# Attention with a running maximum: where the scans, a product, a clip and a rounding stand

**Trace summary.** How to read it: one execution, slowest core, us unless ns; L and a number is a source line. 1 busy time by engine, 2 the same in 40 slices (tenths; PEclk the granted TensorE clock), 3 DMA queues, 4 the chain that set the end, 5 groups by cost and what they waited for, 6 DMA issues and landing times.

```text
span 418.7 us, 4617 instructions
## 1 busy us (share of the span) xinstructions
PE 387.9 (93%) x1607; PEld 217.5 (52%) x1607; DVE 329.1 (79%) x673; ACT 191.1 (46%) x321; POOL 34.1 (8%) x48
## 2 busy tenths in 40 slices
PE   8784988899999999999999998999989999999994
PEld 3342656687966486354655453345535434443462
DVE  4899999998974996989998998698646871474575
ACT  3354669563156413636165464262057535235332
POOL 1123323211000000000000000000000000000002
PEclk9999899999999999999999999999999999999998
DMA  7400000040000000000000000000000000000001
GB/s 240 182 0 2 0 1 0 2 164 2 0 2 0 2 0 0 2 0 1 2 1 0 2 0 25 2 0 0 2 0 0 27 1 0 0 0 2 0 2 50
DMA packets 5033, 7.45 MB, mean 18 GB/s; under 512 B 1042, under 2 KB 3731, under 8 KB 4883
## 3 DMA queue, kind: packets, MB, share of 16 engines
q1 hardware_dynamic: 4176, 5.26, 3.6%
q10 hardware_dynamic: 834, 1.91, 1.3%
HBM read 6.12 MB, written 1.05 MB: 17 GB/s over the span
## 4 chain that ended last, share of the span: by engine, by line
PE 66%; DVE 22%; ACT 6%; issue 2%; DMA 1%; POOL 1%; SPq 0%; POOLq 0%; DVEq 0%; ACTq 0%
PE ring L1393 23%; PE ring L1373 7%; PE ring L1388 4%; PE bankA L200 4%; DVE e2v L968 3%; PE ring L1375 3%; PE ring L1419 2%; PE ring L1425 2%; PE bankA L302 2%; PE timebank L302 2%; PE bankA L276 2%; PE specbank L276 2%; PE ring L1420 2%; PE bankA L204 1%; DVE hm L1609 1%
## 5 line engine op out<-in xcount | busy, mean ns | idle before, releaser
L1393 PE MATMUL ring<-hm,wc 128*128 128x512 f32 (+1 forms) x252 | 108.6, 580 | 0.0
L1393 PEld LDWEIGHTS ring<-hm,wc 128*128 128x128 f32 x252 | 46.1, 190 | 61.0 <-issue 52.9
L1609 DVE SCALAR_TENSOR_TENSOR hm<-xtm,cst,h 128x512 f32<-128x512 bf16 x48 | 33.1, 746 | 2.1 <-ACT h L1513 2.1
L1525 ACT ACTIVATE gts<-ring 128x512 f32<-128x512 f32 (+1 forms) x18 | 9.9, 550 | 47.8 <-PE ring L1393 47.8
L1513 ACT ACTIVATE h<-ring,vec 128x512 f32<-128x512 f32 x32 | 21.7, 689 | 18.6 <-PE ring L1375 16.2
L200 PE MATMUL bankA<-wconv,h2w 128*128 128x256 f32 x128 | 30.0, 380 | 0.0
L200 PEld LDWEIGHTS bankA<-wconv,h2w 128*128 128x128 f32 x128 | 24.0, 191 | 3.3
L1373 PE MATMUL ring<-zs,wc 128*128 128x512 f32 x40 | 20.6, 598 | 2.2 <-DVE zs L1699 2.2
L1388 PE MATMUL ring<-hm,wc 64*128 64x512 f32 (+1 forms) x84 | 20.7, 571 | 0.9 <-DVE hm L1609 0.9
L1522 ACT ACTIVATE sps<-ring 128x512 f32<-128x512 f32 x16 | 9.6, 597 | 26.4 <-PE ring L1393 26.4
L1697 DVE SCALAR_TENSOR_TENSOR f2e<-hl,f2e 128x512 f32<-128x512 f32 (+1 forms) x9 | 5.7, 631 | 19.2 <-ACT hl L1559 19.2
(11 more groups left out here) (284 smaller groups left out, 806.4 us busy)
## 6 DMA issues: line engine op xcount, KB each, us to landing
wc<-in_w_c SPq DMA_DIRECT2D x1, 1664.0 KB, 6.9
out<-xall SPq DMA_DIRECT2D x8, 128.0 KB, 1.9
cst<-in_const ACTq DMA_DIRECT2D x1, 838.5 KB, 8.1
wc<-in_x_feat SPq DMA_DIRECT2D x1, 768.0 KB, 9.5
wc<-in_k_time ACTq DMA_DIRECT2D x1, 512.0 KB
bconv<-in_bcast SPq DMA_DIRECT2D x1, 512.0 KB, 10.2
w32s<-in_w SPq DMA_DIRECT2D x1, 288.0 KB, 9.9
wc<-in_x_feat ACTq DMA_DIRECT2D x1, 256.0 KB, 3.8
```

The costliest lines, as they stand in the source:

```text
L1393: ins = pe.matmul(dst[:, at], wc[:, w:w + P], hm[:, seat(j, made + g - 1), at], start=False, stop=(g == PAIRS - 1))
L1525: act.activation(dst[:, slot, at], src[:, at], ACT.Tanh, scale=0.5).then_inc(S["kept"], 1)
L1609: dve.scalar_tensor_tensor(hm[:, seat(j, k), :], picked, cst[:, C_EG + g:C_EG + g + 1], h[:, g, :], ALU.is_equal, ALU.mult).then_inc(S["hm ...
```

**Timings so far.**

- time, median of 3 runs: 420.9 us (420.9 to 421.85)
- profiled execution, its time / its span: 420.89 / 418.7 us
- granted TensorE clock, mean: 0.991
- busy: TensorE / VectorE / ScalarE / GpSimd: 93% / 79% / 46% / 8%
- chain that ended last: TensorE / VectorE / ScalarE: 66% / 22% / 6%
- turns 1, 2, 3 of VectorE begin (maxima): 25.4, 44.3, 63.4 us
- a scan of 128x256 (line 960), mean: 738 ns (numerator), 725 ns (denominator)
- reciprocal (line 968): 3.35 us, one per chunk
- rounding of 128x512, its five steps: 0.36, 0.43, 0.69, 0.69, 0.43 us
- turn 2: statistics end / rounding's input ready / rounding begins: 48.6 / 55.8 / 56.8 us

**Reference program.**

```python
def step(carry, kv):                      # over 1024 tokens, 2 batches, 128 features
    num, den, mx = carry
    ck, cv = kv
    max_out = jnp.maximum(mx, ck + tf)
    e1 = jnp.exp(mx - max_out)
    e2 = jnp.exp(ck + tf - max_out)
    out = (e1 * num + e2 * cv) / (e1 * den + e2)
    max_st = jnp.maximum(mx + td, ck)
    e1s = jnp.exp(mx + td - max_st)
    e2s = jnp.exp(ck - max_st)
    return ((e1s * num + e2s * cv, e1s * den + e2s, max_st), out)
...
x = _layernorm(x + (r * rwkv @ Wo))
x_q = (x.astype(bfloat16).astype(float32) / s_in).astype(jnp.float8_e4m3fn)
x = _layernorm(x + (x_q @ k_q * (s_in * s_k) + bias))
# then the second layer: convolution by spectra, and a mixture of experts
```

**Change tried.**

- In turns 1 to 3 the two scans of the denominator move to between the first norm's statistics and their aggregation; the numerator's two scans stay behind the variance.
- The product of exponential and values moves from VectorE to GpSimd, at the head of its turn.
- The rounding of the activations takes four steps in place of five: ScalarE writes a second scaled copy (by 2^20 more), VectorE masks it to its exponent with a half set, and adds and subtracts the larger of it and a floor in one instruction each. The rounding of the kernel matrix keeps five steps.
- ScalarE's clip (Relu) of the output's exponent goes ahead of the two copies of `window`, its exponential stays behind them.

```diff
--- before.py
+++ after.py
@@ -58,6 +58,8 @@
 DT = 0.1
 RATIO_TOP = 60.0
 LN2 = float(np.log(2.0))
+OVER = float(np.float32(3.4028234e38) / np.float32(464.0))
+LOW = 1.5 * 2.0 ** 14
 
 
 V_TD, V_TF, V_MIX, V_BF1, V_BE1, V_BS1, V_BR1, V_BH1 = 0, 1, 2, 5, 7, 11, 12, 13
@@ -142,12 +144,14 @@
         assert self.n == self.per, (self.n, self.per)
 
 
-def variance(dve, steps, y, scratch, var_ready, shift=None):
+def variance(dve, steps, y, scratch, var_ready, shift=None, between=None):
 
     stats, mv, ve, rstd = scratch
     tiles = y.shape[1]
     for j in range(tiles):
         steps.go(dve.bn_stats(stats[:, j, :], y[:, j, :]))
+    if between:
+        between()
     steps.wait()
     for j in range(tiles):
         steps.go(dve.bn_aggr(mv[:, j, :], stats[:, j, :]))
@@ -435,15 +439,14 @@
             kq = sb("kq", [P, P], BF16, st)
             kbias = sb("kbias", [P, P], BF16, st)
             k8 = sb("k8", [P, P], BF16, st)
-            der = sb("der", [P, 9], F32, st)
-            DTD, DOM, DRI, DRK, DSS, DTOP, DEXP = 0, 1, 4, 5, 6, 7, 8
+            der = sb("der", [P, 10], F32, st)
+            DTD, DOM, DRI, DRK, DSS, DTOP, DEXP, DRB = 0, 1, 4, 5, 6, 7, 8, 9
             biasf = sb("biasf", [R_ALL, CTRL], F32, st)
             taken = sb("taken", [R_ALL, CTRL], BF16, st)
             warm = sb("warm", [P, 512], BF16, st)
             kt = wc[:, BATCH * (1 + SEQ):BATCH * (1 + SEQ) + KLEN // P * INNER].rearrange("p (k c) -> p k c", c=INNER)
             dskip = sb("dskip", [1, INNER], F32, st)
             q32 = sb("q32", [P, TOK], F32, st)
-            qm = sb("qm", [P, TOK], F32, st)
             kf = sb("kf", [P, 2, P], F32, st)
             mx = sb("mx", [P, BATCH, 1 + SEQ], F32, st)
             num = sb("num", [P, BATCH, 1 + SEQ], F32, st)
@@ -454,6 +457,7 @@
             expo = sb("expo", [P, 3, TOK], F32, st)
             e2v = sb("e2v", [P, TOK], F32, st)
             dif = sb("dif", [P, TOK], F32, st)
+            qb = sb("qb", [P, TOK], F32, st)
             dn = e2v
             rwkv = sb("rwkv", [P, TOK], F32, st)
             ta = rwkv
@@ -478,8 +482,7 @@
                 steps.link(eng.tensor_scalar(tmp, tmp, 2.0 ** -6, 1.5 * 2.0 ** 20, ALU.max, ALU.mult))
                 steps.link(eng.tensor_tensor(src, src, tmp, ALU.add))
                 steps.link(eng.tensor_tensor(src, src, tmp, ALU.subtract))
-                over = float(np.float32(3.4028234e38) / np.float32(464.0))
-                r(eng.tensor_scalar(dst, src, over, 1.0 / over, ALU.mult, ALU.mult))
+                r(eng.tensor_scalar(dst, src, OVER, 1.0 / OVER, ALU.mult, ALU.mult))
 
 
 
@@ -518,6 +521,7 @@
             relu_ready = sem("relu_ready")
             exp_state = sem("exp_state")
             exp_out = sem("exp_out")
+            values_weighed = sem("values_weighed")
             scans_done = sem("scans_done")
             denominator = sem("denominator")
             numer_product = sem("numer_product")
@@ -631,8 +635,14 @@
                     act.activation(expo[:, 0:2, :], expo[:, 0:2, :], ACT.Exp).then_inc(exp_state, 1)
 
                 def output_exps(c):
+                    output_clip(c)
+                    output_exp(c)
+
+                def output_clip(c):
                     act.wait_ge(dif_ready, c + 1)
                     act.activation(expo[:, 2, :], dif[:, :], ACT.Relu, scale=-1.0, bias=der[:, DTOP:DTOP + 1]).then_inc(relu_ready, 1)
+
+                def output_exp(c):
                     act.wait_ge(relu_ready, c + 1)
                     act.activation(expo[:, 2, :], expo[:, 2, :], ACT.Exp, scale=-1.0, bias=der[:, DTOP:DTOP + 1]).then_inc(exp_out, 1)
 
@@ -675,9 +685,10 @@
                     if c > 0 and valid(c):
                         if c < CHUNKS - 1:
                             state_exps(c)
+                        output_clip(c)
                         if valid(c - 2):
                             window(c - 2)
-                        output_exps(c)
+                        output_exp(c)
                         copy_key(c + 1)
                     if valid(c - 2) and c >= CHUNKS:
                         window(c - 2)
@@ -690,7 +701,8 @@
 
                         act.activation(xbf[:, :], pst[:, :], ACT.Copy).then_inc(xbf_ready, 1)
                         act.wait_ge(xbf_ready, c)
-                        act.activation(q32[:, :], xbf[:, :], ACT.Identity, scale=der[:, DRI:DRI + 1]).then_inc(xs_ready, 1)
+                        act.activation(q32[:, :], xbf[:, :], ACT.Identity, scale=der[:, DRI:DRI + 1])
+                        act.activation(qb[:, :], xbf[:, :], ACT.Identity, scale=der[:, DRB:DRB + 1]).then_inc(xs_ready, 1)
                     pieces(act, c - 2, (0,))
                     if c == CHUNKS:
                         keep_odd(act, 0, 1, pskv)
@@ -876,6 +888,13 @@
                     pool.wait_ge(part_cast, n)
                     pool.tensor_tensor(biasf[:, :], biasf[:, :], taken[:, :], ALU.subtract).then_inc(part_off, 1)
 
+                def weighed(c):
+
+                    pool.wait_ge(exp_state, c + 1)
+                    pool.wait_ge(v_copied, c + 1)
+                    after(pool, rwkv_ready, c)
+                    pool.tensor_tensor(e2v[:, :], expo[:, 1, :], vsb[:, :], ALU.mult).then_inc(values_weighed, 1)
+
                 def attended(c):
 
                     pool.wait_ge(denominator, c + 1)
@@ -885,6 +904,8 @@
                     pool.tensor_tensor(pair(ta[:, :]), pair(ta[:, :]), prev(num, c), ALU.add).then_inc(numerator, 1)
 
                 def one(c):
+                    if valid(c):
+                        weighed(c)
                     if valid(c - 1):
                         pool.wait_ge(var1, c)
                         after(pool, x1_ready, TILES * (c - 1))
@@ -904,7 +925,7 @@
                 pool.wait_ge(b_var, 1)
                 pool.tensor_tensor(normB[3][:, :], normB[2][:, :], neghalf[:, :], ALU.pow).then_inc(b_rstd, 1)
 
-            REC, MID, END = 3, 13, 10
+            REC, MID, END = 2, 12, 10
 
             def first_dve(dve):
                 s = Steps(dve, setup)
@@ -922,6 +943,7 @@
                     dve.wait_ge(q_in, 4 * 16)
                     s.go(dve.reciprocal(der[:, DRI:DRI + 2], bcs[:, B_SIN:B_SIN + 2]))
                     s.link(dve.tensor_tensor(der[:, DSS:DSS + 1], bcs[:, B_SIN:B_SIN + 1], bcs[:, B_SK:B_SK + 1], ALU.mult))
+                    s.go(dve.tensor_scalar(der[:, DRB:DRB + 1], der[:, DRI:DRI + 1], 2.0 ** 20, None, ALU.mult))
                     s.link(dve.tensor_scalar(kf[:, 0, :], k8[:, :], der[:, DRK:DRK + 1], None, ALU.mult))
                     round_fp8(s, kf[:, 0, :], kq[:, :], kf[:, 1, :], s.link)
 
@@ -949,16 +971,22 @@
                     dve.tensor_tensor(pair(expo[:, 1, :]), pair(ksb[:, :]), cur(mx, c), ALU.subtract).then_inc(key_expo, 1)
                     dve.scalar_tensor_tensor(pair(dif[:, :]), pair(ksb[:, :]), vec[:, V_TF:V_TF + 1], prev(mx, c), ALU.add, ALU.subtract).then_inc(dif_ready, 1)
 
-                def scans(c):
+                def scan(c, state, adds):
+                    for b in range(BATCH):
+                        at = slice(b * WIN, (b + 1) * WIN)
+                        dve.tensor_tensor_scan(state[:, b, ds(c * WIN + 1, WIN)], expo[:, 0, at],
+                                               adds[:, at], state[:, b, ds(c * WIN, 1)], ALU.mult, ALU.add).then_inc(scans_done, 1)
+
+                def scan_denominator(c):
 
                     dve.wait_ge(exp_state, c + 1)
-                    dve.wait_ge(v_copied, c + 1)
                     rec.chunk(c, REC)
-                    rec.link(dve.tensor_tensor(e2v[:, :], expo[:, 1, :], vsb[:, :], ALU.mult))
-                    for b in range(BATCH):
-                        for state, add in ((num, e2v[:, b * WIN:(b + 1) * WIN]), (den, expo[:, 1, b * WIN:(b + 1) * WIN])):
-                            dve.tensor_tensor_scan(state[:, b, ds(c * WIN + 1, WIN)], expo[:, 0, b * WIN:(b + 1) * WIN],
-                                                   add, state[:, b, ds(c * WIN, 1)], ALU.mult, ALU.add).then_inc(scans_done, 1)
+                    scan(c, den, expo[:, 1, :])
+
+                def scan_numerator(c):
+
+                    dve.wait_ge(values_weighed, c + 1)
+                    scan(c, num, e2v[:, :])
 
                 def output(c):
                     dve.wait_ge(exp_out, c + 1)
@@ -975,17 +1003,20 @@
                     dve.tensor_tensor(rwkv[:, :], ta[:, :], dn[:, :], ALU.mult).then_inc(rwkv_ready, 1)
                     rec.end()
 
-                def residual_mid(c):
+                def residual_mid(c, between=None):
 
                     mid.chunk(c, MID)
                     dve.wait_ge(wo_done, c + 1)
                     after(dve, x1_ready, TILES * c)
-                    variance(dve, mid, pso[:, :].rearrange("p (j d) -> p j d", j=TILES), norms[0][0:4], var1, norms[0][4])
```

(13 more changed lines are left out.)

**Estimate beforehand.** The prediction took VectorE to bound the second to fourth chunks and TensorE the rest from about 86 us. Chunk terms 0.3 + 0.5 - 0.1 + 0.85 = 1.55 us gave 419.4 us, range 417.9 to 421.2.

**Effect.** Run time went up by 0.6%.

The changed kernel takes 424.38 us in the median of 9 runs (422.44 to 424.71), the kernel before 420.95 us (9 runs): ratio 1.006, 95% interval 1.0047 to 1.0073.

A forecast was written before the change was run, and what follows sets the result against it.

The forecast's parts named there:

- VectorE sets the chain up to about 86 us: Second to fourth chunk: VectorE nearly without a gap; from about 86 us TensorE sets the chain, so earlier gains reach the end.
- The product comes off VectorE, and the scans only change places at 0.73 us each: Per chunk: VectorE loses the product, 688 ns; the denominator's scans keep 0.73 us each in their new place.
- In turn 2 VectorE stands idle about 0.6 us: Third chunk: exponentials end at 49.20, 0.6 us after the statistics; product saved and idle cancel, 0.1 us lost in all.
- GpSimd is the one that gets slower beside VectorE's scans: First chunk: GpSimd is slower beside the scans (its power 1.44 us there, 1.01 later), so the product ends about 1.3 us after the copied values.
- The rounding's input comes about 0.35 us after the reciprocal in turn 1: Second chunk: scans end 0.6 us earlier, input about 0.35 after the reciprocal; with the shorter rounding 0.5 us won.
- Nothing else follows from a late norm: No stated term: the forecast has variance, power, normalising and rounding input late, but counts no later loss on TensorE.
- The shorter rounding and the clip ahead of the copies win 0.4 us each per place: Rounding: one step, 427 ns, less per chunk; fourth chunk: clip 0.4 us of a 0.73 us wait, rounding 0.43, 0.85 won.
- the sum: Gains over the four chunks: 0.3 + 0.5 - 0.1 + 0.85 = 1.55 us, with rounding and clip among their parts.
- First chunk, 0.3 us won: First chunk: the product still stands ahead of the numerator's scans, ending about 1.3 us after the copied values; 0.3 us won.
- The way to the other side: Each chunk: GpSimd's product takes 2 us or more, numerator, power and normalising wait; about 421.6 us; slower by over 0.3%: 0.12.

**Why the prediction was wrong.**

The main cause of the measured outcome: GpSimd's product of exponential and values reads two tiles from SBUF at the time at which VectorE's scans of the denominator read two, and it is VectorE that stands still. Of each pair one scan took 1.66 to 1.86 us instead of 0.73, and since the scans had been put ahead of the norm's aggregation, the variance and all behind it came late. With GpSimd only writing zeros there, so with the product left out, all eight scans took 0.72 to 0.75 us and the kernel 418.4 us, against 423.75 us with the product on the same chip. Both halves are needed: with the product alone put back on VectorE the kernel took 419.65 us, with the scans alone put back behind the variance 418.63 us, both under the 421 to 422 us of the kernel before. ScalarE's second scaled copy makes the loss larger: with the five-step rounding back and no second copy the changed kernel took 423.23 us, and its three turns 62.67 us instead of 64.18 and 64.25 us, against 60.97 us before.

The Trainium skill, "SBUF — State Buffer", section "Who interferes with whom", states that a VectorE instruction with two SBUF inputs contends with a GpSimd instruction that reads SBUF and not with one that only writes it, and that the loser is blocked and not slowed. The scans agree: held by 1.14 us (1.86 less 0.72) beside a product of 1.27 us, not held beside 0.98 us of writes. The same page of the Trainium skill names one more case, a VectorE instruction in a two-port mode; a tensor_scalar of 128x4 that took 0.61 and 1.01 us beside the product, and 0.17 us elsewhere, fits that. This tensor_scalar also shows that a shared tile isn't the reason, as it touches none of the product's.

Point by point:

- *VectorE sets the chain up to about 86 us, and what is won or lost before reaches the end.* Right. From the forward transform to the end all kernels needed 332.4 us.
- *The product comes off VectorE, and the scans only change places at 0.73 us each.* This is the step that failed. The product's 0.69 us went, and 0.9 to 1.1 us of standing still came in its place; VectorE's busy time didn't fall (329.1 and 329.0 us).
- *In turn 2 VectorE stands idle about 0.6 us, as the denominator's scans now come ahead of the end of their exponentials.* Right: 0.66 us.
- *GpSimd is the one that gets slower beside VectorE's scans.* Wrong engine. The product took 1.27 us beside scans, as long as its product beside the reciprocal had taken in the kernel before. The rows had shown GpSimd's small power slower beside VectorE (1.44 us against 1.01 us), and that was carried over to the product without asking what VectorE would pay.
- *The rounding's input comes about 0.35 us after the reciprocal in turn 1 and at 0.5 us later than before in turn 2.* The mechanism was right and its size was not: the waits were 0.63, 0.78 and 0.63 us in turns 1 to 3. The hold isn't the reason in turn 1, as it delays VectorE's own reciprocal as much as the variance: with GpSimd only writing and no scan held the waits were 0.63 us in turns 1 and 2 as well. The times of the kernel before already gave it, as an estimate: input ready at 35.63 us, later by the pair of scans (1.39 us) and the second copy (0.72 us), against a reciprocal that ends 0.69 us before 37.79 us, makes 0.64 us. In turn 3 the prediction had no such wait; there was none with GpSimd only writing, where VectorE waited 0.71 us for the output's exponential instead.
- *Nothing else follows from a late norm.* Not said, but so summed. TensorE stood idle 3.63 us instead of 1.42 us in turn 1, then ran eight matmuls in 5.30 us instead of 3.60 us at a granted clock of 0.80 over that stretch; ScalarE's copies of their result stand ahead of the linear part's output, and VectorE waited 0.68 us for that. In turn 2 it was 0.42 us, behind eight matmuls at 3.41 instead of 1.89 us (granted clock 0.76 from 55 to 62 us, 1.00 before). From the start of the statistics to the start of the reciprocal the three turns lost 0.86 us, since there the product that VectorE no longer makes (0.69 us a turn) sets off most of the hold (about 1.1 us); from the reciprocal to the next turn they lost 2.35 us, although the rounding itself was 0.36 us a turn shorter. So against the kernel before, the larger part of the net loss is in what waited for the norm. Against the kernel in which GpSimd only writes, with the same order everywhere, the three turns lost 4.75 us: 3.2 us are the held scans themselves and 1.1 us the waits for the linear part's output, of which that kernel has none. How much of it the clock alone made was not tried.
- *The shorter rounding and the clip ahead of the copies win 0.4 us each per place.* Right where the norm isn't late. Alone, with the product and the scans as before, they gave 419.13 us, ratio 0.9943, and 1.9 us less over the three turns, where the sum had 1.7; the clip gave nearer 0.7 us (1.07 us less in turn 3, 0.4 of it by the rounding). In the changed kernel the shorter rounding was a loss of 1.5 us over the three turns, as VectorE waited there for ScalarE's second copy.
- *First chunk, 0.3 us won.* Nearly: from the state exponentials to the next maxima 13.88 us against 14.07. The hold struck the second scan there too (1.75 us), but the product ran under it.
- *The way to the other side: the product takes 2 us or more beside the scans, and everything waits for it, 421.6 us.* Its shape, a norm that comes late in each chunk, was that of the real loss; it named the wrong engine for the delay and had too little for the consequences. A time slower by over 0.3% was given a chance of 0.12.

**What to carry to other kernels.**

Before moving work to GpSimd, list what VectorE runs in that window. Here a GpSimd product of 1.27 us cost VectorE nothing beside the norm's aggregation (0.38 us with and without it), 0.9 to 1.1 us beside a scan with two SBUF operands, and 0.44 and 0.84 us beside a small tensor_scalar. Don't put an instruction that may be held ahead of a small one on which a chain over several engines depends: here 3.2 us of hold, two thirds of it paid for by the saved products, became a loss of 3.2 us over three turns together with the waits behind it. With the scans left behind the variance the product on GpSimd does no harm, but no run shows a gain from it: 418.63 us (418.49 to 419.7) with it there, 419.13 us (418.79 to 419.5) with it on VectorE, and 59.14 against 59.09 us over the three turns. What pays in this change is the shorter rounding and the clip.

**What the runs showed of the hardware beyond that.**

- The start of a record doesn't tell who is held. In turn 1 the product's record begins 0.16 us before the scan's and the scan is held. In turn 2 the scan's record begins at 51.34 and the product's at 51.38 us, and the scan is held (1.86 us) while the product takes 1.27 us. The page of the Trainium skill named above says that the one that issues first gets the pair of ports for the whole instruction; with records 0.04 us apart the measurement only shows that the earlier start in the records gave no protection.
- In turn 1 TensorE idles ahead of the transposes and the eight matmuls of the spectra, and the length of that idle time alone doesn't say whether the granted clock falls. It fell after 3.63 us (the changed kernel; the spectra took 5.30 us) and after 2.57 us (product back on VectorE; 5.30 us, granted clock 0.72 from 34 to 40 us), and not after 1.79 us (scans behind the variance; 3.60 us) nor after 2.71 us (GpSimd only writing; 3.60 us, granted clock 1.00).
